# Attention with a mixture of experts: the next head's queries are projected one step after the scores begin, the values of the head two steps later

## The edit

TensorE projects the queries of head `i + 1` in step 1, where the values of head `i` were, and the values of head `i` in step 3, where those queries were. ScalarE and VectorE take their halves in a matching order: VectorE adds the bias (`full_q`) in step 1, ScalarE casts the high query halves in steps 2 and 3, and both handle the values in step 3. VectorE makes the first low half of the next queries in step 3 and the second (`low_q(i, 1)`) only in step 0 of that head. The semaphores are matched to the new order.

```diff
@@ TensorE: project_q, project_k, project_v
-                    pe.wait_ge(v_low, 2 * i - 1 + half)
+                    pe.wait_ge(k_low, 2 * i - 1 + half)
...
-            def project_k(i, half):
+            def project_k(i, half, fresh=False):
                 h, par = i % H, i // H % 2
-                pe.wait_ge(q_full, 2 * i + half + 1)
+                if fresh:
+                    pe.wait_ge(q_full, 2 * i + half + 1)
+                else:
+                    pe.wait_ge(v_low, 2 * i - 1 + half)
...
-            def project_v(i, half):
+            def project_v(i, half, more):
                 h, par = i % H, i // H % 2
-                pe.wait_ge(k_low, 2 * i + half + 1)
+                if more:
+                    pe.wait_ge(q_full, 2 * i + half + 3)
+                else:
+                    pe.wait_ge(k_low, 2 * i + half + 1)
@@ TensorE: attention
                     scores(i, 1)
-                    project_v(i, 0)
-                    project_v(i, 1)
+                    if more:
+                        project_q(i + 1, 0)
+                        project_q(i + 1, 1)
                     scores(i, 2)
...
                     scores(i, 3)
-                    if more:
-                        project_q(i + 1, 0)
-                        project_q(i + 1, 1)
+                    project_v(i, 0, more)
+                    project_v(i, 1, more)
                     scores(i, 4)
@@ ScalarE: attention
                     softmax_exp(i, 1)
-                    high_v(i, 0)
-                    high_v(i, 1)
                     high_probs(i, 1)
                     softmax_exp(i, 2)
                     if old:
                         high_o(i - 1, 2)
+                    if more:
+                        high_q(i + 1, 0)
                     high_probs(i, 2)
                     softmax_exp(i, 3)
+                    high_v(i, 0)
+                    high_v(i, 1)
+                    if more:
+                        high_q(i + 1, 1)
                     high_probs(i, 3)
                     softmax_exp(i, 4)
-                    if more:
-                        high_q(i + 1, 0)
                     if old:
                         high_o(i - 1, 3)
-                    if more:
-                        high_q(i + 1, 1)
                     high_probs(i, 4)
@@ VectorE: full_q
                 if i:
                     dve.wait_ge(q_high, 2 * i)
+                    dve.wait_ge(q_low, 2 * i)
@@ VectorE: attention
                 low_q(i0, 0)
-                low_q(i0, 1)
                 low_k(i0, 0)
...
                     block_max(i, 0)
+                    low_q(i, 1)
                     mix_at(0)
                     low_k(i, 1)
...
                     block_max(i, 1)
-                    low_v(i, 0)
-                    low_v(i, 1)
+                    if more:
+                        full_q(i + 1, 0)
+                        full_q(i + 1, 1)
                     mix_at(2)
...
                     block_max(i, 3)
                     mix_at(4)
                     if more:
-                        full_q(i + 1, 0)
-                        full_q(i + 1, 1)
+                        low_q(i + 1, 0)
+                    low_v(i, 0)
+                    low_v(i, 1)
                     block_max(i, 4)
                     mix_at(5)
                     if old:
                         add_y(i - 1, 2, mixed(5))
                         low_o(i - 1, 3)
-                    if more:
-                        low_q(i + 1, 0)
-                        low_q(i + 1, 1)
                     block_max(i, 5)
```

More of the change, by code:

```diff
@@ L633, in attention @@
                 project_q(i0, 1, True)
-                project_k(i0, 0)
-                project_k(i0, 1)
+                project_k(i0, 0, True)
+                project_k(i0, 1, True)
                 for i in range(i0, i1):
```

## The program it belongs to

```python
xn = _layernorm(x, axis=-1)
# attention, for each of b = 4 sequences and h = 16 heads; q keeps its (b, h, t, dh) reshape
q = (x @ Wq + bq).reshape(b, h, t, dh)
k = (x @ Wk + bk).reshape(b, t, h, dh).transpose(0, 2, 3, 1)
v = (x @ Wv + bv).reshape(b, t, h, dh).transpose(0, 2, 1, 3)
logits = jnp.einsum('bhtd,bhds->bhts', q, k) * scale
weights = jax.nn.softmax(logits + mask, axis=-1)
out = jnp.einsum('bhts,bhsd->bhtd', weights, v)
attn = out.transpose(0, 2, 1, 3).reshape(b, t, h * dh) @ Wo + bo
# experts
routed = (y_ts.reshape(N, TOPK, C) * w[:, :, None]).sum(axis=1)
x = x + attn + (shared + routed)
```

## Baseline

| | before |
|---|---|
| time, median of 3 runs | 2056.73 us (2055.09 to 2061.36) |
| the profiled execution's own time | 2065.55 us |
| its span | 2063.8 us |
| TensorE matmul busy | 1683.7 us (82%) |
| VectorE busy | 1502.6 us (73%) |
| ScalarE busy | 1090.3 us (53%) |
| GpSimd busy | 1101.2 us (53%) |
| granted TensorE clock, mean | 0.925 |

### Its profile

The page is one execution under the profiler, slowest core; times in us unless marked ns, Lnnn a source line. Parts: engine busy times, 40 slices in busy tenths (PEclk is TensorE's granted clock), DMA queues, the critical chain, the costliest instruction groups (busy, mean ns, idle before and its releaser), DMA issues. The chain is left out here.

```text
span 2063.8 us, 49196 instructions
## 1 busy us (share of the span) xinstructions
PE 1683.7 (82%) x19016; PEld 1307.4 (63%) x19016; DVE 1502.6 (73%) x3148; ACT 1090.3 (53%) x2300; POOL 1101.2 (53%) x920
## 2 busy tenths in 40 slices
PE   1253089999999999999967788899899999888887
PEld 1242067777777777777756666677666666666665
DVE  5598956666667676666634478888888888888875
ACT  1520056666666666666622265555555555555564
POOL 0510046666666666666620066666666666666543
PEclk9676589999999999999977599999999999999999
DMA  5225067777665666656657566667666676667655
GB/s 182 102 102 196 0 129 135 134 136 129 123 110 104 123 103 101 105 103 104 109 130 218 171 112 121 119 120 147 120 122 121 117 139 120 122 119 144 118 90 109
DMA packets 695996, 253.35 MB, mean 123 GB/s; under 512 B 642384, under 2 KB 682145, under 8 KB 695008
## 3 DMA queue, kind: packets, MB, share of 16 engines
q1 hardware_dynamic: 668096, 204.12, 52.7%
q0 software_dynamic: 19232, 37.84, 7.2%
q10 hardware_dynamic: 8448, 8.39, 1.2%
HBM read 61.30 MB, written 54.66 MB: 56 GB/s over the span
## 5 line engine op out<-in xcount | busy, mean ns | idle before, releaser
L448 POOL TENSOR_TENSOR prob<-prob 128x128 f16<-128x128 f32 (+7 forms) x512 | 673.5, 1316 | 809.0 <-ACT prob L784 805.7
L777 ACT ACTIVATE prob<-prob,nmax 128x128 f32<-128x128 f32 (+7 forms) x512 | 398.0, 777 | 625.4 <-DVE prob L1135 568.0
L601 PE MATMUL ps_s<-kT,qT 128*128 128x512 f16 (+3 forms) x2304 | 460.6, 328 | 9.2 <-DVE prob L1135 5.7
L616 PE MATMUL ps_o<-probT,vh 128*128 128x256 f16 (+1 forms) x3840 | 434.4, 267 | 4.9 <-DMA probT<-prob 4.9
L1135 DVE TENSOR_SCALAR_CACHE_REDUCE prob<-ps_s,neg_scale 128x128 f32<-128x128 f32 (+7 forms) x512 | 408.8, 808 | 2.0 <-PE ps_s L603 1.8
L616 PEld LDWEIGHTS ps_o<-probT,vh 128*128 128x128 f16 x3840 | 372.0, 100 | 52.7 <-issue 5.8
L784 ACT CAST prob<-prob 128x128 f16<-128x128 f32 (+7 forms) x512 | 341.3, 667 | 2.9 <-DMA probT<-prob 0.6
L627 PE MATMUL ps_y<-wo,oT 128*128 128x256 f16 x1536 | 212.3, 275 | 126.5 <-DVE oT L1150 115.8
L601 PEld LDWEIGHTS ps_s<-kT,qT 128*128 128x128 f16 x2304 | 201.7, 99 | 162.9 <-issue 19.6
L567 PE MATMUL ps_t<-xT,wq 128*128 128x64 f16 x6144 | 195.2, 194 | 62.4 <-DMA xT<-xn_columns 61.0
L627 PEld LDWEIGHTS ps_y<-wo,oT 128*128 128x128 f16 x1536 | 136.2, 98 | 165.3 <-DVE oT L1150 136.7
(11 more groups left out here) (182 smaller groups left out, 1713.5 us busy)
## 6 DMA issues: line engine op xcount, KB each, us to landing
dispatched<-zeros SPq DMA_DIRECT2D x16, 512.0 KB, 5.4
probT<-prob SPq DMA_TRANSPOSE x512
ex<-dispatched SPq DMA_DIRECT2D x16, 512.0 KB, 4.3
expert_out<-eo ACTq DMA_DIRECT2D x16, 512.0 KB, 3.8
resid<-in_L_attn_x_dram SPq DMA_DIRECT2D x2, 2048.0 KB, 11.2
xn_rows<-xn SPq DMA_DIRECT2D x8, 512.0 KB, 3.0
xn_columns<-xnth SPq DMA_DIRECT2D x16, 256.0 KB, 2.3
xT<-xn_columns SPq DMA_DIRECT2D x8, 512.0 KB, 5.8
```

The source lines that it names most:

```text
L448: pool.tensor_tensor(low_cols(j), prob_cols(j).rearrange("p (r k) -> p r k", k=P), high_cols(j), ALU.subtract).then_inc(p_low, 1)
L601: pe.matmul(s_cols(j, lo, hi), qT[:, u, a, j * P:(j + 1) * P], kT[:, u, c, lo:hi], start=(n == 0), stop=(n == 2 and hi < w))
L616: mm = pe.matmul(ps_o[:, lo:2 * P], vh[:, u, a, r * D:(r + 1) * D], probT[:, PT_AT[c] + 2 * r + s, lo:], start=(r + n == 0), stop=(r == 2 ...
L777: nc.scalar.activation(prob_cols(j), prob_cols(j), ACT.Exp, bias=nmax[:, j:j + 1], scale=-1.0, accum_out=rsum[:, i % 2, j:j + 1]).then_inc ...
```

## Forecast, written ahead of the run

The prediction took VectorE's list with its waits for ScalarE to bound the late heads and a nearly full TensorE the early ones. Savings of 53 and 25 us, together 78 us, gave 1979 us, range 1962 to 2012.

## Measured

New time over old: 0.9645, so faster.

The changed kernel took 1983.76 us (median of 4 runs, 1983.25 to 1989.53) beside 2058.22 us (median of 4 runs) for the kernel before: a ratio of 0.9645, 95% interval [0.9621, 0.9669], so 74.5 us less.

A forecast was written before the change was run, and what follows sets the result against it.

The forecast's parts named there:

- one stall: Early heads, TensorE's first projection by Wo: 21.8 us in 22 waits, 1.0 us a head, most of it to go.
- The rival: For the swap-only kernel: gain comes from TensorE's better order and higher granted clock, so 1984 us within 5; no chance given.
- low values: Late heads, VectorE's wait for ScalarE ahead of the low value halves: 1.14 us in step 1, 0.35 in step 3.
- output half: Late heads, VectorE's 0.46 us wait for ScalarE ahead of an output half goes, as no query cast stands ahead.
- low keys: Late heads, VectorE's 0.75 us wait there takes in the second low query half, 0.64 us, leaving 0.1 us.
- The late heads as a whole: Heads 32 to 63: waits of 1.9 us a head go, counted as 1.7 us; 53 us over 31 heads.
- The change adds and removes no work: Late heads, VectorE's list: 23.0 us of work stays, and only its waits of about 4.3 us are moved.
- TensorE's lower clock of 0.94: Late heads: at this granted clock TensorE stands near its own 25.1 us, so 1.7 us counted instead of 1.9.
- The early heads: VectorE reaches block 5 about 1 us sooner, saving 0.8 us a head over 31 heads, 25 us.
- The sum: Whole kernel: 53 us from late heads and 25 us from early heads, together 78 us less.
- The strongest way to slower: Step 5: keys' projection waits for late values, 0.5 us a head over 62 heads, 2088 us; chance of slower 0.04.

## Looking back

### Why the prediction was right, and where its sizes were off

**The main cause.** VectorE's own list, with its waits for ScalarE, set the pace of the late heads, and the change took 1.75 us of that idle time out of each of them (4.35 to 2.60 us). In each early head TensorE stood 1.0 us waiting for VectorE's low output half behind blocks 5 and 6, and VectorE now reaches block 5 about 1 us sooner, since the pair of low query halves (1.28 us) no longer stands ahead of it. Late heads went from 27.35 to 25.88 us, early heads from 24.35 to 23.32 us, and the two stretches make 73.2 of the 81.8 us between the two profiled executions. The larger part of the cause is the second low half of the queries, which left the list ahead of block 5 and fell into VectorE's wait for the high keys: moved alone, it brought 2058 to 2019.1 us. With that half one step later, outside of the wait, the changed kernel took 2018.7 us instead of 1983.8.

**Who is the bound.** The prediction said that VectorE's list, with its waits for ScalarE, sets the late heads, and TensorE the early ones but for one stall. This held. Before, the late head took the same 27.3 us with TensorE busy for 23.7 or 25.1 us of it; after, the early head holds 23.22 us of TensorE in 23.30 us and none of the waits listed before. The rival, that TensorE's own order brings the gain, is out: with that order alone (queries and values swapped, both low query halves left ahead of block 5) the kernel took 2141.1 us. Nor is it TensorE's clock: late heads took 27.3 us before at a granted clock of 0.94 as at 1.00.

**The waits in a late head: 1.9 us said to go, 1.75 measured.** Term by term: low values 1.14 to 0.35 us said, 1.14 to 0.36 measured; output half 0.46 us said to vanish, 0.40 measured and gone; low keys 0.75 to 0.1 us said, 0.78 to 0.11 measured. A wait ahead of the first low key half, which the prediction left as it was, grew by 0.1 us (1.07 to 1.17).

**The late heads as a whole: 1.7 us a head said, 1.47 measured.** The step that was mis-sized is "The change adds and removes no work". VectorE's busy time grew by 0.27 us a head, net (23.03 to 23.29), because its instructions now meet GpSimd's at other places: the expert add behind block 4's maximum took 1.01 us instead of 0.50, the low query half in step 0 took 1.21 us instead of 0.68, and two other expert adds shrank by 0.47 and 0.13 us. With GpSimd's subtraction of block 3 cut to a quarter the first of these was back at 0.48 us, the late head at 25.43 us and the kernel at 1972.5 us, so this collision alone costs 0.45 us a head, 11.3 us in all. The prediction had taken 0.2 us off for TensorE's lower clock of 0.94; the trace after shows a clock of 1.00 in these heads, so that reason for a smaller gain did not come about. Nor do 31 heads gain the same: 31 times 1.47 would be 45.6 us, and 41.3 were measured, mostly since the last stretch, without a next head, became 2.7 us longer.

**The early heads: 0.8 us a head said, 1.1 measured** (24.42 to 23.32 us, mean of 29). The prediction kept 0.2 us of the stall of 1.0 us; all of it went, and so did the few longer heads (up to 25.57 us before). With TensorE busy for 23.22 of 23.30 us, it is the bound there now.

**The sum: 78 us said, 74.5 us measured by the medians, 81.8 between the two profiled executions.** It came out close in part by luck, because the misses offset each other. For the late heads 53 us was said and 41.3 measured in the profiled executions, for the early ones 25 us said and 31.9 measured, and another 8.7 us came from the parts that the prediction left out (filling and draining the pipeline, the experts).

**The strongest way to slower, said to be the keys' projection waiting for the late values**, did not come about: no wait of TensorE for the values ahead of the keys is listed in the whole trace (ahead of the keys there is one wait, of 0.3 us, for the bias add of the queries). There was another way, and a larger one. The swap of queries and values alone, with both low query halves left where they were, is 80 us slower than the kernel before, timed beside it (2141.1 to 2061.0 us), because GpSimd begins its subtraction of block 4 ahead of low query work that it followed before: 0.22 us ahead of the pair in late heads, 0.27 us ahead of its second half in early ones. The pair then takes 2.3 to 2.5 us instead of 1.28. Two runs show it: casting the second query half later on ScalarE, so that VectorE begins first, brought 2141.1 to 2039.5 us, and cutting GpSimd's subtraction to a fifth brought it to 2066.8 us. The change as made escapes this, since only 0.69 us of low query work is left in step 3 and none ahead of block 5. The prediction saw that this move gains 0.64 us a head; it did not see that without it the swap loses.

**What each part is worth.** The low query half alone brings 39 us (2058.2 to 2019.1), the swap without the collision, with ScalarE's second query cast where it was before, 18 us (2057.7 to 2039.5), the change with both 74.5 us. In the late heads they simply add up (0.63 and 0.81 us of 1.47); in the early heads each leaves a part of the same stall (0.3 and 0.9 us a wait), and only both remove it. The rest of the surplus was not traced.

### What to carry to other kernels

When two engines hand work back and forth, put an independent piece of one engine's work into the wait that ends at the other, not just anywhere else: moving a low query half of 0.68 us into the wait for the keys saved 0.63 us a late head, and placing it one step later, outside of the wait, cost 0.81 us. Before moving an elementwise instruction with both inputs in SBUF on VectorE, look at what GpSimd does at the new place and which of the two begins first; a lead of 0.2 to 0.3 us decided over 1 us of length, and the sign of the change. And a change of several parts should be priced by part: here the swap alone is 3.9% slower, and the whole 3.6% faster.

### What the runs showed of the hardware

VectorE's instructions with both inputs in SBUF and GpSimd's subtractions excluded each other, and the one that began second was drawn out. With queries and values swapped and both low query halves still together, the pair of halves took 2.31 us in a late head, where GpSimd had begun 0.22 us ahead; where VectorE had begun both halves first, the pair took 1.28 us, and GpSimd's subtraction of block 4 1.70 to 1.73 us instead of 1.39. Even VectorE's 8-element scaling behaves so. In the late head of the changed kernel it begins 0.13 us behind GpSimd's large subtraction (shown merged with the next, small one) and takes 2.09 us; in the early head it begins 0.10 us ahead and takes 0.17 us:

```profile
1506.31 2.59 POOL L448 TENSOR_TENSOR prob<-prob 128x1024 f16<-128x1024 f32 x2 [0.60 <-ACT prob L790]
1506.44 2.09 DVE L1153 TENSOR_TENSOR yscale<-rinv,out_scale 128x8 f32<-128x8 f32 x1
...
571.98 0.17 DVE L1153 TENSOR_TENSOR yscale<-rinv,out_scale 128x8 f32<-128x8 f32 x1
572.08 2.13 POOL L448 TENSOR_TENSOR prob<-prob 128x1024 f16<-128x1024 f32 x1 [0.31 <-ACT prob L790]
...
572.25 0.88 DVE L1169 SCALAR_TENSOR_TENSOR resid<-ps_y,yscale,resid 128x256 f32<-128x256 f32 x2
...
573.04 0.41 DVE L1157 SCALAR_TENSOR_TENSOR oT<-ps_o,oT 128x256 f16<-128x256 f32 x1
```

Instructions of VectorE with one input in PSUM did not lengthen. In the last two lines the adds from `ps_y` (two, 0.48 us each) and the low output half (from `ps_o`, 0.41 us) run inside GpSimd's subtraction. Over the whole trace of the changed kernel 211 of the 512 adds and 39 of the 256 output halves begin during such a subtraction, and none took over 0.49 and 0.43 us. The Trainium skill, SBUF — State Buffer, section "SBUF: two separate sides", says of the ports that VectorE and GpSimd share: "The shared pair is an **exclusive lock**, not a bandwidth split", taken for the whole instruction by whichever begins first, VectorE's instructions with two SBUF inputs included, against a GpSimd instruction that reads SBUF. This case's traces agree, with the 1.28 and 2.31 us of the pair and the 1.39 and 1.70 us of GpSimd.

TensorE's clock mattered in some early heads of the kernel with the swap alone. Two waits stood close together, 0.54 and 1.42 us, and the granted clock of the stretch behind them was 0.58, between the two levels of 1.2 GHz (0.5) and 2.4 GHz (1.0):

```profile
603.76 0.33 PE L607 MATMUL ps_s<-kT,qT 128*128 128x128 f16 x3 [0.54 <-DVE prob L1142]
...
605.57 1.05 PE L633 MATMUL ps_y<-wo,oT 128*128 128x256 f16 x6 [1.42 <-DVE oT L1157]
606.40 2.45 PE L622 MATMUL ps_o<-probT,vh 128*128 128x256 f16 x12
```

```profile
603.00:605.50 2.50, 0.61 (x6) 0.24 (x4) 1.82 (x6) 1.85 (x4) 2.20 (x2) 1.00 0.02 4
605.50:609.00 3.50, 3.44 (x20) 2.65 (x21) 1.89 (x6) 2.64 (x5) 2.87 (x2) 0.58 0.61 113
```

The products with the values in this stretch took 2.45 us, where the same 12 took 1.31 us in the changed kernel. Heads of about 26.85 us stand among heads of 25.44 us: 18 of the 29 early ones, by estimate 25 us of the 2141 (18 times 1.41). In the late heads of the same kernel, which VectorE sets, the head took 28.1 us at a granted clock of 0.94 as at 1.00. So in the early heads a collision between VectorE and GpSimd was paid for a second time on TensorE, which takes no part in it.
